# Graph-network kernel: three tiles of 20 steps fetched row by row, attribute loads in pairs ahead of the rows, and twelve bf16 products of constants in each step of TensorE

## The edit

- Three tiles of the last super of each turn are fetched by rows (384 rows in place of 256): 56 x 3 by SyncE, 8 and 12 rows a step, and 72 x 3 by ScalarE, 12 rows a step.
- The attributes and the numbers of nodes are loaded for two supers at once, into four slots in place of two, and issued ahead of the rows of their step; the first nodes for the loads of table rows are read four at a time.
- The spilled steps are 2, 3, 12 and 13 in place of 1, 6, 11 and 16, and the spilled supers come back two in one load.
- Ahead of `scat` in each step TensorE does 12 bf16 products of 96 x 96 constants, written into columns of PSUM that nothing reads (not in the raw spilled steps).
- Some small buffers share memory with others, and two engines wait for the stores of tabA before the statistics of the edge layer.

```diff
-SPILLED = (1, 6, 11, 16)
+SPILLED = (2, 3, 12, 13)
...
-FT = 2
-ROW_SPLIT = (0, 64, P)
-FROM = (3, 0)
-ROWS = ((8, 8, 8, 8, 8, 8, 8, 8, 8, 8, 8, 8, 8, 8, 8, 8),
-        (8, 8, 8, 8, 8, 8, 8, 8, 8, 8, 8, 8, 8, 8, 8, 8))
+FT = 3
+ROW_SPLIT = (0, 56, P)
+FROM = (2, 0)
+ROWS = ((12, 8, 12, 8, 12, 8, 12, 8, 12, 8, 12, 8, 12, 8, 12, 8, 8),
+        (12, 12, 12, 12, 12, 12, 12, 12, 12, 12, 12, 12, 12, 12, 12, 12, 12, 12))
...
-        Gs = sb("Gs", [P, TS * C])
+        Gs = sb("Gs", [P, 2, TS * C])
...
-        eaS = sb("eaS", [KZ, 2, SE], BF16)
-        dlB = sb("dlB", [KB, 2, SE], BF16)
+        eaS = sb("eaS", [KZ, 4, SE], BF16)
+        dlB = sb("dlB", [KB, 4, SE], BF16)
...
+            def load_pair(i, u, n):
+                sp.wait_ge(z_done, n - 2)
+                load_ea(super_at(i, u), pair_at(i, u))
+                sp.wait_ge(oht_done, n - 2)
+                load_dl(super_at(i, u), pair_at(i, u))
...
                 for u in range(PER):
                     n, b, s = PER * i + 3 + u, (u + 1) % 2, super_at(i, u)
-                    sp.wait_ge(z_done, n - 1)
-                    load_ea(s, b)
-                    sp.wait_ge(oht_done, n - 1)
-                    load_dl(s, b)
+                    if u == 0:
+                        load_pair(i, u, n)
                     sp.wait_ge(hmm_done, n - 1)
-                    load_bw(s, b)
-                    if spilled_step(u + 1):
+                    if not spilled_step(u) and ring_step(u) % 4 == 0:
+                        group = firsts(s)
+                    load_bw(s, b, None if spilled_step(u) else group[ring_step(u) % 4])
+                    if u % 2 and u < PER - 1:
+                        load_pair(i, u + 1, n + 1)
+                    if spilled_step(u + 1) and u % 2:
                         sp.wait_ge(hpre_done, n - 2)
                         load_spilled(super_at(i, u + 1))
                     fetch_rows(sp, 0, mybir.EngineType.SP, i, u)
...
+            def keep_warm(b):
+                for _ in range(12):
+                    pe.matmul(ps[0:C, 6 + b, IW + W + 8:IW + W + 8 + C], weS[:, :], weS[:, :], start=True, stop=True)
+
...
                         if not raw_u:
                             pe.wait_ge(sadd_done, 2 * n - 4)
+                            keep_warm(1 - b)
                             scat(n - 1, 1 - b)
```

More of the change, by code:

```diff
@@ L115, in gnn_kernel @@
         idx = sb("idx", [P, 2], I32)
-        base = sb("base", [1, NS + 1], I32)
+        base = sb("base", [1, NS + 2], I32)[0:1, 1:NS + 2]
         ident = sb("ident", [P, P])
@@ L134, in gnn_kernel @@
         col = sb("col", [C, 16])
-        rw = sb("rw", [C1, 9, C])
-        sumR = sb("sumR", [C, NCH])
-        sumQ = sb("sumQ", [C, NCH])
+        rw = rO[0:C1, 3, SE - 9 * C:SE].rearrange("c (k n) -> c k n", k=9)
+        assert 3 * SE + SE - 9 * C >= NT + TS
+        sumR, sumQ = Hpre[0:C, 0, 0:NCH], Hpre[0:C, 1, 0:NCH]
         nsR = sb("nsR", [C, NQS])
@@ L361, in fetch_rows, with pair_at @@
                 eng.dma_start(GX[p:p + 1, (j + m) % FT, :], tabA[bass.ds(values[m], 1), :]).then_inc(rows_in[e], 16)
+        def pair_at(i, m):
+            return (4 + m) // 2 % 2, PER // 4 * i + (4 + m) // 4 + 1, (4 + m) % 4
         def turn_at(i, u):
@@ L498, in _, with load_ea, load_dl, firsts @@
                 sp.wait_ge(spilled[b], 16 * (NE // RS))
[L501 to L509, removed]
-                sp.dma_start(Bw[:, b, :], tabB[bass.ds(first * 3, KB), :]).then_inc(bw_in[b], 16)
+            dloc_flat = dloc_rows.rearrange("(o s) n -> o (s n)", o=1)
+            def load_ea(s, at, n=2):
+                half, _, slot = at
+                sp.dma_start(eaS[0:KS, slot:slot + n, :].rearrange("r b n -> r (b n)"), attrs(s * SE, n * SE))\
+                    .then_inc(ea_in[half], 16)
+            def load_dl(s, at, n=2):
+                half, _, slot = at
+                sp.dma_start(dlB[:, slot:slot + n, :].rearrange("w b n -> w (b n)"),
+                             dloc_flat[0:1, bass.ds(s * SE, n * SE)].to_broadcast([KB, n * SE])).then_inc(dl_in[half], 16)
+            def firsts(s):
+                _, values = nc.values_load_multi_w_load_instructions(
+                    base[0:1, bass.ds(s, 4)], engines=[mybir.EngineType.SP], min_val=0, max_val=N,
+                    skip_runtime_bounds_check_because="dst holds numbers of nodes, N in the padding")
+                return values
+            def load_bw(s, b, first=None):
+                if first is None:
+                    first = sp.value_load(base[0:1, bass.ds(s, 1)], min_val=0, max_val=N)
+                sp.dma_start(Bw[:, b, :], tabB[bass.ds(first * 3, KB), :]).then_inc(bw_in[b], 16)
+            def load_pair(i, u, n):
[3 more added lines that the diff above has]
+                load_dl(super_at(i, u), pair_at(i, u))
             def load_spilled(s):
-                sp.dma_start(Gs[:, :], spill[bass.ds(s, 1), :, :].rearrange("o p n -> (o p) n")).then_inc(gs_in, 16)
+                sp.dma_start(Gs[:, :, :], spill[bass.ds(s, 2), :, :].rearrange("s p n -> p s n")).then_inc(gs_in, 16)
             sp.wait_ge(ea_zero_set, 2)
@@ L520, in _ @@
                 sp.wait_ge(b_out[k], 16 * len(range(k, QB, 3)))
+            load_ea(NE, pair_at(0, -3), 1)
+            load_dl(NE, pair_at(0, -3), 1)
+            load_ea(NE + 1, pair_at(0, -2))
+            load_dl(NE + 1, pair_at(0, -2))
             for n in range(3):
[L522 to L527, removed]
                 if n == 2:
@@ L546, in _ @@
                     fetch_rows(sp, 0, mybir.EngineType.SP, i, u)
[L548 to L551, removed]
+            sp.wait_ge(z_done, NS - 2)
+            load_ea(NS, pair_at(NIT, 0), 1)
+            sp.wait_ge(oht_done, NS - 2)
+            load_dl(NS, pair_at(NIT, 0), 1)
             sp.wait_ge(flag_done, 1)
@@ L578, in _ @@
                 sp.wait_ge(y_out[k], 16 * (QT + (k == 0)))
-            sp.wait_ge(ea_in[1], 16 * turn_at(NIT, 0))
-            sp.wait_ge(dl_in[1], 16 * turn_at(NIT, 0))
+            sp.wait_ge(ea_in[0], 16 * pair_at(NIT, 0)[1])
+            sp.wait_ge(dl_in[0], 16 * pair_at(NIT, 0)[1])
         @block.gpsimd
@@ L719, in _ @@
                 load_attrs(k)
+            for b in range(4):
+                act.wait_ge(a_out[b], 16 * (QT + (b == 0)))
             for c in range(NCH):
@@ L899, in _, with zmm, xt_tiles @@
             pe.matmul(ps[C:C1, 2, 0:C], col[:, 1:2], w3[:, :], start=True, stop=True).then_inc(const_done, 1)
-            def zmm(s, b, n):
-                pe.wait_ge(ea_in[b], n * 16)
+            def zmm(at):
+                half, n, slot = at
+                pe.wait_ge(ea_in[half], n * 16)
                 for k in range(2):
-                    last = pe.matmul(ps[0:C, k, :], weS[:, :], eaS[:, b, 512 * k:512 * k + 512],
+                    last = pe.matmul(ps[0:C, k, :], weS[:, :], eaS[:, slot, 512 * k:512 * k + 512],
                                      start=True, stop=True)
                 last.then_inc(z_done, 1)
-            def xt_tiles():
+            def xt_tiles(g):
                 for t in range(TS):
-                    last = pe.matmul(ps[0:C, t // 4, (t % 4) * P:(t % 4 + 1) * P], Gs[:, t * C:(t + 1) * C], ident[:, :],
+                    last = pe.matmul(ps[0:C, t // 4, (t % 4) * P:(t % 4 + 1) * P], Gs[:, g, t * C:(t + 1) * C], ident[:, :],
                                      start=True, stop=True)
@@ L938, in _ @@
             pe.wait_ge(ones_set, 2)
-            zmm(0, 0, 1)
+            zmm(pair_at(0, -3))
             pe.wait_ge(relz_done, 1)
-            zmm(1, 1, 1)
+            zmm(pair_at(0, -2))
             hmm(0, 0, 1)
             pe.wait_ge(relz_done, 2)
-            zmm(2, 0, 2)
+            zmm(pair_at(0, -1))
             hmm(1, 1, 1)
@@ L947, in _ @@
             pe.wait_ge(relz_done, 3)
-            zmm(3, 1, 2)
+            zmm(pair_at(0, 0))
             pe.wait_ge(hpre_done, 1)
@@ L957, in _ @@
                         if raw_u:
-                            pe.wait_ge(gs_in, 16 * (super_at(i, u) + 1))
-                            xt_tiles()
+                            pe.wait_ge(gs_in, 16 * (2 * i + SPILLED.index(u) // 2 + 1))
+                            xt_tiles(u % 2)
                             pe.wait_ge(sadd_done, 2 * n - 4)
@@ L962, in _ @@
                             pe.wait_ge(xt_copied, super_at(i, u) + 1)
-                        zmm(n + 1, 1 - b, turn_at(i, u + 1))
+                        zmm(pair_at(i, u + 1))
                         pe.wait_ge(hpre_done, n - 1)
@@ L1134, in _ @@
             step(dve.memset(room[0:C1, LC:NP], 0.0))
+            for b in range(4):
+                dve.wait_ge(a_out[b], 16 * (QT + (b == 0)))
             for c in range(NCH):
@@ L1155, in _, with oht @@
                 step(dve.tensor_copy(ps[:, 6 + b, IW + W:IW + W + 1], iota_p[:, :]))
-            def oht(s, b, n):
-                dve.wait_ge(dl_in[b], n * 16)
-                dve.tensor_tensor(OHT[:, b, :], dlB[:, b, :],
+            def oht(b, at):
```

(21 more changed lines are left out.)

## The program it belongs to

```python
def _mlp(h, W, b, gamma, beta):
    h = jax.nn.relu(h @ W + b)
    mu, var = mean(h, 0), mean(square(h - mean(h, 0)), 0)
    return gamma * (h - mu) * jax.lax.rsqrt(var + EPS) + beta

node_feat = _mlp(x, W_node, ...)
edge_feat = _mlp(edge_attr, W_edge, ...)
message = _mlp(concatenate([x[src], x[dst], edge_feat], 1), W_msg, ...)
agg = segment_sum(message, dst, num_segments=12500)
x = layernorm(x + agg + node_feat)
```

## The kernel as it stood

| | before |
|---|---|
| median of the runs | 4084.68 us |
| the profiled execution: time, span | 4078.59 us, 4076.2 us |
| TensorE busy | 3225.1 us, 79% |
| VectorE busy | 1805.6 us, 44% |
| ScalarE busy | 1282.1 us, 31% |
| GpSimd busy | 3033.8 us, 74%, of it 2937.2 us in 3113 gathers |
| mean granted clock of TensorE | 0.84 |

### One profiled run, no edit

One profiled execution on the slowest core, in us unless ns is written; L12 is line 12 of the kernel. 1 busy time (PEld: TensorE's weight loads), 2 busy tenths in 40 slices (PEclk: granted clock), 3 DMA queues, 4 the chain that ended last, 5 costly groups with the idle time before them and its releaser, 6 DMA issues.

```text
span 4076.2 us, 80154 instructions
## 1 busy us (share of the span) xinstructions
PE 3225.1 (79%) x18852; PEld 2716.0 (67%) x18852; DVE 1805.6 (44%) x3397; ACT 1282.1 (31%) x1874; POOL 3033.8 (74%) x3237
## 2 busy tenths in 40 slices
PE   6788888178888878788787888877788777778787
PEld 5452222078887777777777777877777777777776
DVE  3769999233343333333333333333333333333335
ACT  0638998122222222222222222222222222222224
POOL 7777777777777777777777777777777777777774
PEclk9999999988888787787877877778877888887876
DMA  7855555334344344343433434444343444443432
GB/s 219 301 152 145 143 142 143 110 92 99 88 104 100 88 97 99 89 97 90 96 95 93 97 93 97 97 94 97 93 96 90 96 96 94 97 93 96 96 92 63
DMA packets 296579, 444.10 MB, mean 109 GB/s; under 512 B 139682, under 2 KB 149212, under 8 KB 291844
## 3 DMA queue, kind: packets, MB, share of 16 engines
q1 hardware_dynamic: 181805, 250.37, 20.9%
q0 software_dynamic: 101664, 156.36, 19.7%
q10 hardware_dynamic: 12652, 32.64, 3.1%
HBM read 379.74 MB, written 59.30 MB: 108 GB/s over the span
## 4 chain that ended last, share of the span: by engine, by line
POOL 61%; issue 23%; PE 6%; SPq 4%; DMA 2%; DVE 1%; ACTq 1%; ACT 1%; DVEq 0%; POOLq 0%
POOL G L606 61%; PE ps L922 2%; SPq L361 1%; PE ps L933 1%; DMA G<-tabA,idx_all 1%; ACTq L361 1%; PE ps L842 1%; DMA eaS<-pieces 1%; SPq L399 1%; DVE Hpre L1172 1%; PE ps L906 1%; PE ps L1000 0%; SPq L356 0%; PE ps L925 0%; PE ps L924 0%
## 5 line engine op out<-in xcount | busy, mean ns | idle before, releaser
L606 POOL DMA_INDIRECT G<-tabA,idx_all x3113 | 2937.2, 944 | 970.0 <-issue 964.8
L922 PEld LDWEIGHTS ps<-w3p,rO 97*128 97x128 f32 x6448 | 1233.0, 231 | 73.3 <-issue 21.7
L922 PE MATMUL ps<-w3p,rO 97*128 97x96 f32 x6448 | 1264.5, 334 | 0.0
L933 PE MATMUL ps<-HXb 128*97 128x137 f32 x6448 | 1116.3, 341 | 181.1 <-DVE gacc L1199 160.2
L933 PEld LDWEIGHTS ps<-HXb 128*97 128x97 f32 x6448 | 1029.9, 210 | 204.6 <-DVE gacc L1199 181.4
L1172 DVE TENSOR_TENSOR Hpre<-ps,G 128x768 f32<-128x768 f32 x303 | 290.2, 958 | 1424.5 <-DMA G<-tabA,idx_all 1162.8
L735 ACT ACTIVATE rO<-ps 96x1024 f32<-96x1024 f32 x404 | 411.2, 1018 | 1167.0 <-issue 851.2
L742 ACT ACTIVATE HXb<-Hpre 128x768 f32<-128x768 f32 x403 | 341.1, 846 | 1312.1 <-DVE Hpre L1172 1083.9
L925 PE MATMUL ps<-Bw,rO 120*128 120x96 bf16 x3224 | 743.5, 231 | 0.0
L906 PE MATMUL ps<-eaS,weS 96*96 96x512 bf16 x808 | 291.1, 447 | 501.1 <-DMA eaS<-pieces 300.2
L1159 DVE TENSOR_TENSOR rO<-dlB,ps 120x1024 bf16<-120x1024 bf16 x404 | 491.0, 1215 | 155.9 <-DMA dlB<-dloc_rows 155.7
(11 more groups left out here) (134 smaller groups left out, 1076.4 us busy)
## 6 DMA issues: line engine op xcount, KB each, us to landing
dlB<-dloc_rows SPq DMA_DIRECT2D x404, 240.0 KB
G<-tabA,idx_all POOLq DMA_INDIRECT x3113
GX<-tabA ACTq DMA_DIRECT2D x2560, 0.4 KB
GX<-tabA SPq DMA_DIRECT2D x2560, 0.4 KB
spill<-G SPq DMA_DIRECT2D x80, 384.0 KB, 3.6
Gs<-spill SPq DMA_DIRECT2D x80, 384.0 KB
room<-pieces ACTq DMA_DIRECT2D x101, 288.0 KB
eaS<-pieces SPq DMA_DIRECT2D x404, 72.0 KB
```

Of the source, the lines that this page charges most:

```text
L606: pool.indirect_dma_start(G[:, s % RS, t * C:(t + 1) * C], None, table, bass.IndirectOffsetOnAxis(ap=idx_all[:, s * TS + t:s * TS + t + 1] ...
L922: pe.matmul(o, rE[:, b, t * P:(t + 1) * P], w3p[:, :], start=True, stop=False)
L933: last = pe.matmul(ps[0:C1, 6 + b, 0:HX], HXb[:, b, t, 0:C1], HXb[:, b, t, :], start=(t == 0), stop=(t == TS - 1))
```

## On the chip

The kernel now needs 0.56% less time.

The kernel after the change took 4060.57 us (median of four runs, 4058.32 to 4062.03) against 4084.0 us before: a ratio of 0.9944, 95% interval 0.9928 to 0.996, or 23.4 us less. That is the forecast of 4060 us, inside its range; the direction and the size were right. Two steps on the way to it were not, as the experiments show: that only the mean pace of the other engines counts, and the size of the twelve products.

A forecast was written before the change was run, and what follows sets the result against it. The prediction took GpSimd's gathers, 1.25 us each, to bound the kernel. One gather less in each of twenty turns saves 25 us, all on the path: 4085 - 25 = 4060 us, between 4048 and 4078 us.

The forecast's parts named there:

- GpSimd bounds the kernel: Where the change acts: GpSimd has 61% of the span in the chain of waits, 23% more between its instructions.
- The sum, 4085 - 25 = 4060 us: Whole kernel: twenty turns each lose one gather of 1.25 us, 25 us in all, if the other engines keep up.
- ScalarE keeps up with twelve rows a step: ScalarE, per step: twelve row loads about 4.55 us, with two activations 6.4 us, under GpSimd's 7.82 us.
- The ring lets the other engines lag, so only their mean pace counts: Main loop: the ring of ten slots lets other engines lag GpSimd by many steps, so only mean pace matters.
- SyncE: up to twelve rows a step, but half as many loads: SyncE's queue: issues up to twelve rows too, but half as many loads of attributes and numbers; no time given.
- The spilled loads in pairs and the earlier loads are off the path: Loads of spilled supers in pairs and loads issued earlier: claimed to lie off the path; no time given.
- The twelve products: TensorE, per step: at most 1.6 us at full clock, nearer 1; a lifted clock pays for most, about 7 us total.
- The strongest way to the other side: TensorE: clock stays 0.80, products cost 1.6 us, 8.0 us a step becomes the bound, near 4130 us; slower 0.12.

## Review

### Why the prediction was right, and where two steps of it were not

The main cause of the outcome: GpSimd issues one gather after the other, 1.25 us each, from the first to the last microsecond of the gathering, and the change takes 20 of 3177 away. It measured 23.4 us; 20 x 1.25 us is 25. With the two tiles by rows put back and all else of the change kept, the kernel took 4095.4 us, beside 4087.0 us for the kernel before: no gain is left.

- **GpSimd bounds the kernel.** Right. Before and after, a stretch of 1000 us of the main loop holds 799 gathers; 61% of the chain of waits was GpSimd's before and 64% after.
- **The sum, 4085 - 25 = 4060 us.** Right, 4060.57 us measured. That it fits to 1 us is partly luck: the kernel before took 4087.0 us on one chip and 4079.4 us on another.
- **ScalarE keeps up with twelve rows a step**, 4.55 us of issuing. Right: 4.62 us measured in one step, and the kernel before with the third tile by rows and 41 issues less on SyncE ran at 4050.8 us (0.993 of before) with ScalarE's twelve rows in it.
- **The ring lets the other engines lag, so only their mean pace counts.** This step failed, for SyncE. With the change whole but for the pairs (each issued as two loads, each first node read by itself) SyncE's list was about 154 us a turn, under the 156 us of gathers, and the kernel took 4205.4 us. The ring gives GpSimd room ahead of the others, but SyncE can be only two steps ahead of TensorE, as the table rows have two buffers. So what it must hold is the pace of the steps with rows: 8.3 us a step in that kernel, where GpSimd has 7.8 us; its 8 us of waiting a turn lay in the steps without rows.
- **SyncE: up to twelve rows a step, but half as many loads.** Right in the outcome, but no sum was made of its list, and it is the condition of the gain. With the third tile by rows alone the kernel took 4233.1 us, 3.6% slower than before, with SyncE's queue on 48% of the chain. The list was about 137 us a turn before; 40 more rows, at about 0.40 us each, and the register reads for them took it to 157, and pairs and grouped reads took it to 129. In the steps with rows it went from 7.4 us a step to 8.4 us, over the 7.8 us that GpSimd gives it, and with the pairs to 7.0 us.
- **The spilled loads in pairs and the earlier loads are off the path.** Right: with the old spilled steps and no products the kernel ran at 0.993 of before, and so did the one with 41 issues less, where each load stands in its old place.
- **The twelve products**, at most 1.6 us and probably near 1 us a step, for about 7 us of TensorE in all. This term was sized too high: they take 0.54 us at the full clock, and TensorE is busy 825 of 1000 us, 6.5 us a step. The mean granted clock rises from 0.80 to 0.85, but that is worth nothing here: without them the kernel took 4063.5 us, 0.9939 of before against 0.9944 with them. The Trainium skill, "TensorE: Matmul & The Clock Gate", section "Back-to-back issue gap", gives a gap of N/2.4 + 2.5 ns for a single isolated warm matmul, by which twelve of 96 columns would take 0.51 us as an estimate, and about 81 ns for each matmul of a sustained stream of weight loads and matmuls at N = 128. The trace's 0.54 us, 45 ns each, lies near the first.
- **The strongest way to the other side** was a TensorE at 8.0 us a step, 4130 us. TensorE was not the danger; SyncE's issuing was, and at 4233 us it would have cost more.

Why SyncE's list sets the pace when no single wait of it is long: it issues in order, and a step's attributes stand behind the rows of the step ahead. With the third tile alone, TensorE waited 487 us and VectorE 517 us for those loads between 1200 and 3800 us, where it had been 166 and 23 us before; the ring filled up, and GpSimd waited 106 us for free slots. The Trainium skill, "DMA: Bandwidth & Descriptors", section "Rules for kernel authors", says that spreading DMAs over engines does not help bandwidth and "only saves sequencer issue time". The trace agrees on what counts here: the core's DMA engines were at a mean share of 0.37 to 0.43 from 2000 to 3000 us in every one of these kernels, and in the slow ones issue time was what ran out.

What stays open: the kernel with two tiles by rows and all else changed was 0.18% slower than the kernel before, with longer gaps between gathers; no run tells which part did it.

### What to carry to other kernels

Moving work off a bounding engine is worth its count times its pitch, here 20 x 1.25 us, only if the queue that takes it has room. Add up that queue's list (issues, register reads, single loads), since busy time does not show it and the chain of waits shows it only when it is too late. Add it up for the steps that carry the work and not only for a whole turn, unless the queue can run far ahead: lists of 7.0 to 7.4 us in a step with rows followed GpSimd's 7.8 us, and lists of 8.3 and 8.4 us did not, though over a turn the one came to 154 and the other to 157 us against 156. The idle time over a turn is no safe margin: it was 20.6 us before, and 16 us of added issues were too much for it. Issuing for two steps at once costs the queue about the time of one, and a faster clock of an engine that is not on the path is worth nothing.

### What the runs showed of the hardware that was not expected

- The issue of a load on SyncE took the same for twice the bytes: 0.83 us for 72 KB, 0.85 us for 144 KB of attributes; 0.47 and 0.46 us for the numbers of nodes (240 and 480 KB).
- A queue that still has idle time can already set the pace: with SyncE waiting 6.7 us of a turn of 163.7 us, the kernel was 3.6% slower. It could not use the idle time of the steps without rows for the steps with them.
- GpSimd's pitch is steady within an execution and differs between executions: 1248.4 to 1251 ns for the same gathers, which over 3157 of them is 8 us, a third of this change's gain. It went with the chip, or the session on it, and not with the kernel: 2.4 ns lie between the three kernels on the one and the three on the other, and 3177 x 2.4 ns is 7.6 us, by which the kernel before differed on the two (4086.98 and 4079.36 us). That the pitch is the whole of that difference is an estimate; those runs of the kernel before left no trace.
